# A complex attention and interference kernel: weight loads, splits and sums of three stages issued and ordered anew

## What was changed

In the attention stage the low halves of the next chunk's folded weights are made by GpSimd instead of DVE, once that step's query jobs have been evacuated. The load of the first interaction weights waits until the first outputs have been read back, and the read-back of the second outputs (`load_out(pool, o_dram, 1)`) moves from the end of the attention block to the start of the interaction block. In the interaction stage the loads of the weights of states 1 to 3 are issued by GpSimd, behind a step's outputs, and no longer by SP; in the second step all 12 transposes of state 0 come ahead of the projection; at the end some loads, evacuations and transposes stand in another order. In the measure stage the norm's matmuls are spread among those of the first output of `measure`, and the sum of the amplitudes' squares, the gains and the layernorm change places on DVE and ACT.

```diff
@@ stage_attend
             sp.wait_ge(s_wtf, len(WJ))
+            sp.wait_ge(seam.s_oin, 16 * RI * HC)
             for ri, src in enumerate((int_r, int_i)):
                 sp.dma_start(carry.wo_rows[:, ri], src[0]...).then_inc(seam.s_int, 16)
@@ gpsimd
+            def next_weights_lo(c):
+                pool.wait_ge(freed["dve"], done(j_o - 1, (c - 1) * NQ + NQ - 1, "dve"))
+                for i, (ri, n) in enumerate(VJ):
+                    pool.wait_ge(s_fhi, c * len(VJ) + i + 1)
+                    nc.gpsimd.tensor_tensor(fold[1][:, ri, n], fold_in[:, i % SLOTS], f32(fold[0][:, ri, n]),
+                                            ALU.subtract).then_inc(s_flo, 1)
+
+            with pool.Fori(0, KD - 1) as c:
                 with pool.Fori(0, NQ) as q:
+                    step(c * NQ + q)
+                next_weights_lo(c + 1)
+            with pool.Fori(0, NQ) as q:
+                step((KD - 1) * NQ + q)
             seam.load_out(pool, o_dram, 0)
             expand(STEPS)
-            pool.wait_ge(seam.s_af, len(WJ))
-            pool.wait_ge(s_out, 16 * (STEPS - NQ + 4))
-            seam.load_out(pool, o_dram, 1)
@@ vector
                     chunk_bias(c + 1)
-                    split_weights(c + 1, range(2))
...
-                if last:
-                    split_weights(c + 1, range(2, SLOTS))
...
-                    if last and j % 4 == 2:
-                        split_weights(c + 1, range(SLOTS + j // 2 - 1, SLOTS + j // 2 + 1))
@@ stage_interact, sync
-                if q == 2 and n + 1 < N and s < STEPS:
-                    if n:
-                        sp.wait_ge(s_tf, turn_0(n + 1))
-                    load_rows(n + 1)
                 if s == STEPS:
                     first_tile_rest()
+                if s == STEPS:
+                    first_tile_cosines()
                 if 2 <= s:
                     store_cosines(s - 2, 1)
                 if s == STEPS:
-                    first_tile_cosines()
+                    post_rows()
@@ gpsimd
-            pool.wait_ge(seam.s_stored, 16 * (NQ * KD + 2))
-            for s in range(2, STEPS):
+            def load_rows(n):
+                if n > 1:
+                    pool.wait_ge(s_tf, turn_0(n))
+                for ri, src in enumerate((int_r, int_i)):
+                    pool.dma_start(rows[:, ri], src[n]...).then_inc(s_rows, 16)
+
+            for s in range(1, STEPS):
                 pool.wait_ge(s_af, n_a * s)
+                pool.wait_ge(seam.s_stored, 16 * min(NQ * (KD - 1) + s + 3, NQ * KD + 2))
                 seam.load_out(pool, o_dram, s)
+                if s % NQ == 2 and s // NQ < N - 1:
+                    load_rows(s // NQ + 1)
@@ tensor
             def attn(s):
                 n, q = step_of(s)
-                pe.wait_ge(s_oin, 16 * RI * HC * (s + 1))
                 if s == 1:
                     pe.wait_ge(s_ahi0, n_a)
+                    for t in range(n_t):
+                        turn_int(n, t)
+                pe.wait_ge(s_oin, 16 * RI * HC * (s + 1))
                 for j, (ri, m) in enumerate(AJ):
-                    if q == 1:
+                    if q == 1 and n:
...
             turn_meas(4)
             turn_meas(5)
-            product(STEPS - 1, range(6, len(MJ)))
+            product(STEPS - 1, {2: 6, 3: 7})
@@ scalar
                 if s == STEPS:
                     first_late_inverse()
+                if 1 <= s <= STEPS:
+                    k1(s - 1, 0)
+                if s == STEPS:
                     meas_hi((6, 7))
                     first_gains()
                 if 1 <= s <= STEPS:
-                    k1(s - 1, 0)
@@ vector
             first_late_cosine()
+            state(s - 1, 0)
             meas_lo((6, 7))
             first_gains()
-            state(s - 1, 0)
@@ stage_measure, tensor
-            def norm(t):
-                at_least(pe, s_n, t)
-                for ri in range(RI):
-                    pe.wait_ge(s_shi, RI * t + ri + 1)
-                    for k in range(KD):
-                        mm = nc.tensor.matmul(banks[B_N][:, 0:1], squares[...], ones[:], ...)
-                mm.then_inc(s_nf, 1)
+            def norm_part(t, nth):        # one of the same eight matmuls
+                ...
             def measure(t):
...
+                            if o == 0:
+                                norm_part(t, i * KD + k)
...
                 superpose(t)
                 turn_amp(t - 1)
-                norm(t)
                 last_layer(t - 1)
                 measure(t)
@@ scalar
                     inverses(t + 2)
-                    gains(t + 2)
...
                 amplitude_squares(t, 1)
+                if t + 2 < TILES and not late_first(t + 2):
+                    gains(t + 2)
                 amplitude(t)
+                if t + 2 < TILES and late_first(t + 2):
+                    gains(t + 2)
@@ vector
                 if t:
                     ampT_lo(t - 1)
-                if 0 < t < TILES - 2:
-                    products(t + 2)
-                if 0 < t < TILES - 1:
-                    weight(t + 1)
+                if t + 1 < TILES:
+                    weight(t + 1)
+                if t + 2 < TILES:
+                    products(t + 2)
                 if t:
                     layer(t - 1)
-                if t + 2 < TILES:
-                    cosines(t + 2)
-                    gains(t + 2)
-                if t > 1:
+                if t == TILES - 1:
                     layernorm(t - 2)
                 norm(t)
+                if t + 2 < TILES and NLATE[t + 2] < 2:
+                    cosines(t + 2)
                 amp_sum(t)
+                if t + 2 < TILES:
+                    if NLATE[t + 2] > 1:
+                        cosines(t + 2)
+                    gains(t + 2)
+                if 1 < t < TILES - 1:
+                    layernorm(t - 2)
```

More of the change, by code:

```diff
@@ L693, in _, with step @@
                 nc.gpsimd.memset(f32(v[:]), 0.0)
-            with pool.Fori(0, KD) as c:
-                with pool.Fori(0, NQ) as q:
[L696 to L702, removed]
+            def step(it):
+                expand(it)
+                pool.wait_ge(freed["dve"], done(j_k + N - 1, it, "dve"))
+                for s in range(2):
+                    nc.gpsimd.tensor_tensor(k_[s][:, :, NKI_, :], const.zero[:].unsqueeze(2).to_broadcast([P, G, P]),
+                                            f32(k_[s][:, :, KI_, :]), ALU.subtract).then_inc(s_nki, 1)
+            def next_weights_lo(c):
[5 more added lines that the diff above has]
+            with pool.Fori(0, KD - 1) as c:
+                with pool.Fori(0, NQ) as q:
+                    step(c * NQ + q)
+                next_weights_lo(c + 1)
+            with pool.Fori(0, NQ) as q:
+                step((KD - 1) * NQ + q)
             pool.wait_ge(freed["dve"], done(n_j - 1, STEPS - 1, "dve"))
@@ L1096, in stage_interact @@
         s_dif, s_sum = sem("int_differences"), sem("int_sums")
+        s_rows = sem("int_rows_in")
+        rows_in = lambda n: (s_rows, 32 * n) if n else (s_int, 32)
         s_tf, s_thi, s_tlo = sem("turn_filled"), sem("turn_hi"), sem("turn_lo")
@@ L1152, in _ @@
         def _(sp):
-            def load_rows(n):
-                sp.dma_start(rows[:, 0], int_r[n].rearrange("(m p) d -> p m d", p=P)).then_inc(s_int, 16)
-                sp.dma_start(rows[:, 1], int_i[n].rearrange("(m p) d -> p m d", p=P)).then_inc(s_int, 16)
             def load_other(j):
@@ L1202, in first_tile_cosines, with post_rows @@
                         sp.dma_start(shared.cos[:, p], cos_dram[p, 0:P]).then_inc(shared.s_cosin, 16)
+            def post_rows():
                 sp.wait_ge(s_tf, turn_0(N) + len(MJ))
@@ L1240, in _ @@
         def _(pool):
-            pool.wait_ge(seam.s_stored, 16 * (NQ * KD + 2))
-            for s in range(2, STEPS):
+            def load_rows(n):
+                if n > 1:
+                    pool.wait_ge(s_tf, turn_0(n))
+                for ri, src in enumerate((int_r, int_i)):
+                    pool.dma_start(rows[:, ri], src[n].rearrange("(m p) d -> p m d", p=P)).then_inc(s_rows, 16)
+            for s in range(1, STEPS):
                 pool.wait_ge(s_af, n_a * s)
+                pool.wait_ge(seam.s_stored, 16 * min(NQ * (KD - 1) + s + 3, NQ * KD + 2))
                 seam.load_out(pool, o_dram, s)
+                if s % NQ == 2 and s // NQ < N - 1:
+                    load_rows(s // NQ + 1)
         @block.tensor
@@ L1257, in turn_int @@
                 if j == 0:
-                    pe.wait_ge(s_int, 32 * (n + 1))
+                    pe.wait_ge(*rows_in(n))
                     at_least(pe, s_m, TT * NQ * n - 1)
@@ L1289, in turn_meas, with product @@
                 mm.then_inc(s_tf, 1)
-            def product(s, beside=()):
+            def product(s, beside={}):
                 n, q = step_of(s)
@@ L1299, in product @@
                     for nth, i in enumerate(Z_ORDER):
+                        g = 3 * t + nth
```

(52 more changed lines are left out.)

## The program it belongs to

```python
sr, si = enc(real weights), enc(imaginary weights)        # (1024, N=4, D=512) each
# 8 heads of 64; attention over the 4 states of one token
w = softmax(sqrt(ar**2 + ai**2 + 1e-8) * HD ** (-0.5))
attn_r = (w @ vr) @ Wo_r.T + bo_r;  attn_i = (w @ vi) @ Wo_i.T + bo_i
# interaction: one complex 512x512 matrix for each of the 4 states
R = einsum('bnd,ned->bne', attn_r, int_Wr) - einsum('bnd,ned->bne', attn_i, int_Wi)
I = einsum('bnd,ned->bne', attn_r, int_Wi) + einsum('bnd,ned->bne', attn_i, int_Wr)
f = cos(phase of state i against state j) * strength[..., None]
sup_r, sup_i = einsum('bijd,bjd->bd', f, R), einsum('bijd,bjd->bd', f, I)
sup_r, sup_i = sup_r / norm, sup_i / norm                 # norm over the 512 columns
mr = sup_r @ meas_Mr.T - sup_i @ meas_Mi.T
mi = sup_r @ meas_Mi.T + sup_i @ meas_Mr.T
amp = sqrt(mr ** 2 + mi ** 2)
out = gelu(layernorm(amp @ post_W.T + post_b))            # (1024, 512)
```

## Baseline

| what | before |
|---|---|
| device time, median of 3 runs | 1575.69 us (1573.33 to 1577.3) |
| the profiled execution's own time | 1577.77 us |
| its span in the profile | 1575.9 us |
| PE busy | 1397.0 us (89%) |
| DVE busy | 1056.9 us (67%) |
| ACT busy | 879.9 us (56%) |
| POOL busy | 222.5 us (14%) |
| mean granted TensorE clock | 0.942 of full speed |

### Its profile

The page is one execution under the profiler, slowest core; times in us unless marked ns, Lnnn a source line. Parts: engine busy times, 40 slices in busy tenths (PEclk is TensorE's granted clock), DMA queues, the critical chain, the costliest instruction groups (busy, mean ns, idle before and its releaser), DMA issues. The chain is left out here.

```text
span 1575.9 us, 27926 instructions
## 1 busy us (share of the span) xinstructions
PE 1397.0 (89%) x10097; PEld 1289.3 (82%) x10097; DVE 1056.9 (67%) x1904; ACT 879.9 (56%) x1526; POOL 222.5 (14%) x131
## 2 busy tenths in 40 slices
PE   6899979989989998997499998998988884799887
PEld 5899869989989998997498997887887673687775
DVE  5600148888889889888342464676888755878963
ACT  3432357677767776674343455665776652655533
POOL 2500014222422242223000000000000000000000
PEclk9899999999999999998799999999999986899998
DMA  7233311132131224125456457869777846543201
GB/s 228 80 120 120 111 71 54 53 134 106 53 133 53 106 93 147 53 106 145 124 147 161 138 164 204 223 176 258 241 201 221 264 147 238 177 166 135 101 1 54
DMA packets 78467, 217.01 MB, mean 138 GB/s; under 512 B 7040, under 2 KB 13504, under 8 KB 74304
## 3 DMA queue, kind: packets, MB, share of 16 engines
q1 hardware_dynamic: 73280, 182.57, 33.4%
q0 software_dynamic: 5120, 33.56, 10.3%
HBM read 131.69 MB, written 84.41 MB: 137 GB/s over the span
## 5 line engine op out<-in xcount | busy, mean ns | idle before, releaser
L67 PE MATMUL bank<-T_then_woT_then_measT_hi,fold_then_intT_hi 128*128 x768 | 221.0, 288 | 9.3 <-DVE fold_then_intT_lo L966 5.8
L68 PE MATMUL bank<-T_then_woT_then_measT_lo,fold_then_intT_hi 128*128 x768 | 218.1, 284 | 0.0
L69 PE MATMUL bank<-T_then_woT_then_measT_hi,fold_then_intT_lo 128*128 x768 | 218.0, 284 | 0.0
L67 PE MATMUL bank<-q_then_out_parts,T_then_woT_then_measT_hi 128*128 128x256 f32 x512 | 153.3, 299 | 23.1 <-DMA q_then_out_parts<-attended 14.0
L67 PE MATMUL bank<-fold_then_intT_hi,attn_hi 128*128 128x512 f32 x384 | 154.2, 402 | 12.0 <-issue 10.1
L67 PEld LDWEIGHTS bank<-T_then_woT_then_measT_hi,fold_then_intT_hi 128*128 128x128 f32 x768 | 148.1, 193 | 13.5 <-issue 6.8
L68 PE MATMUL bank<-fold_then_intT_lo,attn_hi 128*128 128x512 f32 x384 | 152.9, 398 | 0.0
L69 PE MATMUL bank<-fold_then_intT_hi,attn_lo 128*128 128x512 f32 x384 | 152.5, 397 | 0.0
L68 PE MATMUL bank<-q_then_out_parts,T_then_woT_then_measT_hi 128*128 128x256 f32 x512 | 148.4, 290 | 0.0
L68 PEld LDWEIGHTS bank<-T_then_woT_then_measT_lo,fold_then_intT_hi 128*128 128x128 f32 x768 | 148.3, 193 | 0.0
L69 PE MATMUL bank<-q_then_out_parts,T_then_woT_then_measT_lo 128*128 128x256 f32 x512 | 148.3, 290 | 0.0
(11 more groups left out here) (252 smaller groups left out, 3711.8 us busy)
## 6 DMA issues: line engine op xcount, KB each, us to landing
attended<-oT_split SPq DMA_DIRECT2D x17, 2048.0 KB, 7.2
q_then_out_parts<-attended POOLq DMA_DIRECT2D x64, 512.0 KB, 9.4
carry<-states SPq DMA_DIRECT2D x34, 768.0 KB, 6.1
states<-z_out SPq DMA_DIRECT2D x32, 768.0 KB, 4.2
folded_weights<-fold_out SPq DMA_DIRECT2D x32, 384.0 KB, 2.3
carry<-folded_weights SPq DMA_DIRECT2D x32, 384.0 KB, 5.0
cosines_of_pairs<-cosines SPq DMA_DIRECT2D x34, 256.0 KB, 2.1
carry<-cosines_of_pairs SPq DMA_DIRECT2D x34, 256.0 KB, 3.3
```

Source lines behind the costliest of these rows:

```text
L67: nc.tensor.matmul(out, lh, rh, start=first, stop=False)
L68: nc.tensor.matmul(out, lh, rl, start=False, stop=False)
L69: return nc.tensor.matmul(out, ll, rh, start=False, stop=last)
```

## A guess before measuring

PE was taken as the bound, busy 1397 of 1576 us; terms of 16, 6, 6, 3 and 5 us summed to 36 us, cut to 34 us for new waits: 1542 us, 1527 to 1558 in 8 of 10 cases.

## On the chip

New time over old: 0.9924, so faster.

| what | before | after |
|---|---|---|
| device time, median | 1575.69 us | 1563.95 us (1560.55 to 1565.56, 5 runs) |
| ratio, 95% interval | 1 | 0.9924 (0.9905 to 0.9942) |
| profiled execution's own time / span | 1577.77 / 1575.9 us | 1565.15 / 1563.3 us |
| PE, DVE, ACT, POOL busy | 1397, 1057, 880, 223 us | 1385, 1042, 880, 271 us |
| mean granted TensorE clock | 0.942 | 0.942 |

The kernel became 11.7 us faster where 34 us were forecast. Where it went is read by putting the same events of both traces side by side: the lead of the changed kernel at each of them, in us.

The account below looks back on a forecast made before the run.

Parts of the forecast that it names:

- Measure stage, 16 us off: Measure stage: PE's waits for the amplitudes (19.1 us) and the norm's squares (4.0 us) shrink; 16 us off.
- DVE as the bound: Last tiles of the measure stage: DVE, with three late pairs, becomes the bound; no size of its own.
- The small gain forecast from a clock that falls less often: Measure stage: a little of the 16 us off comes from a clock that falls less often.
- The fold's low halves on GpSimd, taken as even: Attention stage, next chunk's folded weights: making their low halves on GpSimd neither wins nor loses time.
- Interaction steps, 5 us off: Interaction stage: outputs and states arrive earlier without the weight load in front of them; 5 us off.
- Barrier into the interaction stage, 6 us off: Between attention and interaction: barrier, 20.8 us of PE standing still, opens earlier without the read-back inside the block; 6 us off.
- 3 us off the wait for the first outputs: At the barrier into the interaction stage: PE's 5.5 us wait for the first outputs falls by 3 us.
- Barrier into the measure stage, 6 us off: PE's 20.2 us wait for DVE's chain shortens, as the cosines' load goes out earlier and states move ahead; 6 us off.
- The sum: Whole kernel: all terms together give 36 us off, cut to 34 us for new waits, so 1542 us.
- The terms ahead of the measure stage: Both barriers, the wait for the first outputs and the interaction steps: 6, 6, 3 and 5 us off.
- the hand-over, put at 9 us: From attention to interaction: 6 us off at the barrier and 3 us off the wait for the first outputs.
- The way to the other side, 1582 us: Boundaries lose 8 us each to GpSimd, transposes add 12 us, measure stage wins little: 1582 us; slower given 0.04.

## Looking back

### Why the prediction was wrong

The forecast was 34 us off, 1542 us, with a range of 1527 to 1558; measured were 11.7 us, 1563.95 us. The main cause is the measure stage, which was forecast to give 16 us and cost about 20: with that stage alone put back the kernel took 1544.55 us, 19.4 us less.

- *Measure stage, 16 us off because the amplitude sum no longer waits for the gains and the norm's matmuls leave a gap.* This is the step that failed, in its sign. The wait for the amplitudes did shrink, from 19.1 to 6.4 us, and the 4.0 us for the squares went. But the cosines, the gains and the layernorm are DVE's work in any order. Ahead of the sum the cosines had run wholly or in part while PE was measuring, and from the third tile on the gains began between 7.2 us before the end of a measurement and 2.6 us after it. Behind the sum they begin 1.5 to 6.9 us after it, all of them between the measurement and the low half of the turned amplitudes that the last layer needs, and PE waited 41.8 us for that operand (2.5 us before). The forecast took off a wait and didn't ask what DVE would do while PE measured: it stood idle, 32.8 us for the norm and 28.0 us for the squares of the amplitudes (6.5 and 11.7 us before); only its wait for the norm's squares fell, from 25.7 to 5.9 us. DVE as the bound was forecast for the last tiles alone, but the third to fifth tile lost most, 3.3 to 6.0 us each. And the norm's matmuls went from a place where PE had time to the stretch that became part of the loop. With only DVE's and ACT's order put back the kernel took 1549.1 us, with only the norm's matmuls put back 1548.6 us: by these medians neither part alone costs more than 4.5 us, the two together 19.4 us. The small gain forecast from a clock that falls less often went the other way: the stage's granted clock was 0.89 before and 0.85 after.
- *The fold's low halves on GpSimd, taken as even.* Wrong in size: made alone, this change took 13.8 us off (1577.0 to 1563.2 us). GpSimd is slower, 1.8 us a piece against 0.94 us, but the pieces come in time; what counted was that DVE, busy for 29 of 32 us at a chunk boundary, got rid of them ahead of outputs that PE waited for. The three boundary steps fell from 36.8, 37.5 and 36.6 us to 32.3 us each in the changed kernel. The Trainium skill, page "GPSIMD Engine Reference", section "Engine selection", sends elementwise work to VectorE because GPSIMD is about twice as slow with two inputs; the trace agrees on the factor (1.8 against 0.94 us), and the run shows that the slower engine wins where the faster one is what PE waits for.
- *Interaction steps, 5 us off.* The mechanism was right and the size too small: with the loads back on SP the kernel was 14.6 us slower. The forecast's 5 us was near what PE's waits for the outputs' DMA lost in the stage (8.5 us before, 4.0 us after); its waits for ACT (8.6 and 2.5 us) and the clock were left out. The two steps concerned took 36.1 and 38.7 us before, at a granted clock of 0.91, and 28.2 and 30.1 us after, at 1.00.
- *Barrier into the interaction stage, 6 us off, and 3 us off the wait for the first outputs.* Wrong: the latter wait fell from 5.5 to 4.7 us only. The barrier did open earlier, 1.4 us behind DVE's last operation instead of 18.1 us, and ACT did wait for the last store (13.0 us) and the transposes for DVE. What was missed is the load of the strengths, 64 KB, issued right behind the 2 MB store: it landed after 17.5 us (2.3 us before), DVE's first real work waited for it, and PE's transposes waited for DVE: 20.8 us of PE's waiting became 13.2, 4.9 and 1.4 us. No run moves that load alone, so this part is a reading of the trace. From PE's last matmul of attention to the end of the second projection it took 40.0 us before and 42.7 us after. With this hand-over put back as it had been the changed kernel took 1561.3 us, 2.6 us less and within the spread: nothing was gained.
- *Barrier into the measure stage, 6 us off.* The trace bears out the amount: from DVE's row of cosines at 1287.51 us (before) and 1260.12 us (after) to the open barrier it took 35.8 us and 28.9 us, and the 5.0 us that the gains had waited for the load of the cosines are gone. PE's own wait at the barrier hardly changed, 20.2 and 19.6 us, since its last product ended sooner too. No run undid this part alone.
- *The sum.* The terms ahead of the measure stage were put at 20 us and came to 34.2 us at its barrier, so the forecast's total would have held with a stage that neither won nor lost. That would have been luck: the fold, put at nothing, and the loads, put at 5 us, brought 13.8 and 14.6 us, and the hand-over, put at 9 us, brought nothing.
- *The way to the other side, 1582 us.* Its terms don't give that sum: three boundaries of 8 us and 12 us for the transposes, on 1576 us, make 1612 us, and the other gains of the forecast (6 us at the barrier into the measure stage, 5 us in the interaction steps, little in the measure stage) don't take off 30 us. Neither term came: the boundary steps became shorter, and the hand-over took 2.7 us more.

### What to carry to other kernels

In a loop of several engines, taking a wait away is worth only what the other engine doesn't give back: write down what the engine does in the slot that it leaves, and whether the work moved comes to stand between two stretches that overlapped. Matmuls that look like cost may be filling a gap; moved into the stretch that nothing overlaps, each of them counts. Look at the engine that is nearly full in the steps that are longer than the others: the largest gains here were 13.8 us from freeing DVE at three such steps, even by giving the work to a slower engine, and 14.6 us from taking the weights' loads out of the way of the outputs.

### What was not expected of the hardware

- In these kernels the barrier between two stages isn't held by a store in flight on SP's queue, but it is by a read-back in flight on GpSimd's. In the changed kernel it opened by 744.06 us though the 2 MB store, issued at 742.78 us, took 10.6 us to land. Before, with a store and a read-back issued at 757.87 and 758.67 us, it opened at 775.87 us, and PE waited 20.8 us in each of the three kernels whose read-back stands inside the block (the one before, that with the fold's change alone, and that with the old hand-over).
- A small load behind a large one waits for it. The issues of the changed kernel from 742 to 775 us:

```profile
attended<-oT_split SPq DMA_DIRECT2D x1, 2048.0 KB, 10.6
q_then_out_parts<-attended POOLq DMA_DIRECT2D x4, 512.0 KB, 12.2
strengths<-in_r_strength SPq DMA_DIRECT2D x1, 64.0 KB, 17.5
```

  The 64 KB took 17.5 us here and 2.3 us before, when the queue was empty. The Trainium skill, page "DMA: Bandwidth & Descriptors", section "Queues, rings and completion order", says that each DMA engine takes the descriptors of one ring in order and goes round between the rings packet by packet. The trace fits both: the strengths came after the store of their own ring, and later than the store alone would explain, while GpSimd's read-back was under way.
